# Silu and small vectors in PSUM, the mamba stage rebuilt, expert loads issued one by one

### Which function is being tuned?

```python
x = x + mamba(_layernorm(x))   # in_proj, 4-tap causal conv, silu, dt = softplus(x @ dt_w.T + dt_b),
                               # 4 heads: h = exp(A*dt)*h + dt*B*x ; y = h.C + D*x
                               # layernorm(y)*ln_w + ln_b, times silu(z), @ out_proj.T
x = x + ffn(_layernorm(x))     # shared expert + 8 experts of hidden 512 (silu), all computed for all rows,
                               # weighted by the softmax of the two largest gate logits of a row
x = x + attention(_layernorm(x))  # 16 heads of width 8, low-rank q, k, v, causal softmax
x = x + ffn(_layernorm(x))     # the same expert weights again
```

### What was edited?

The full-precision Silu is written into the PSUM bank that its input came from (`whole`), in place of the SBUF tile `h_f`, and VectorE reads it there; the bank is free for the next unit only when `h_lo` is made. The layernorm's factor (`ln_rs`) and the small vectors of the choice of experts (`top_s`, `top_if`, `top_p`, `picked`) and of the step sizes move to PSUM, and `xn` becomes a `scalar_tensor_tensor`. In the mamba stage the tap weights come from four transposes instead of a load; B and C are plain fp32 products of `xs_t`, and their split operands are gone; the step sizes use `max(v,0) + log(1+u)` with a rounding correction instead of a reciprocal; rows are finished tile by tile. All of `w_hi` is made by ScalarE, in halves, the last four experts between the units of the first expert layer. Experts' loads are issued one at a time, each behind a semaphore of the mamba stage or the first expert layer. The attention weights' small products move behind the mamba output, with 1 and 4 zero products beside them; the 8, 1, 2 and 7 zero products elsewhere in the mamba stage are gone. The output leaves in two halves.

```diff
+        def whole(n, cols):
+            return PS[:, n % RING, cols] if n < UNITS - 1 else h_last[:, cols]
...
+        tap_rows = PS[:, 4, :].rearrange("p (t n) -> p t n", t=TAPS)
+        picks = PS[:, 5, 384:512]
+        top_s, top_if, top_p = (picks[:, 4 * i:4 * (i + 1)].rearrange("p (a b) -> p a b", a=2) for i in range(3))
+        picked = picks[:, 32:32 + C * NE].rearrange("p (c e) -> p c e", c=C)
...
+        def ln_rs(n, c):
+            return PS[:, 4 + c if n == 1 else 3 - c, 511:512]
...
+            sp.dma_start(X[0:P // 2, :, :], x[0:P // 2]).then_inc(s_x, 16)
+            sp.dma_start(front_s[0:P // 2, :], front_w[0:P // 2]).then_inc(s_front, 16)
+            sp.dma_start(latent_s[:, :], latent_w).then_inc(s_aw, 16)
...
+            expert(0)
+            expert(1)
+            sp.wait_ge(s_ab, 1)
+            expert(2)
+            sp.wait_ge(s_dec, 1)
+            expert(3)
+            sp.wait_ge(s_mix, 1)
+            expert(4)
+            sp.wait_ge(s_mix, NH)
+            expert(5)
+            sp.wait_ge(s_gated, C)
+            expert(6)
+            sp.wait_ge(m_xh[0], C)
+            expert(7)
+            sp.wait_ge(m_up[0], 2)
+            expert(8)
...
-                for c in range(C):
                     act.wait_ge(s_ln_lg, C * n + c + 1)
-                    act.activation(ln_rs[:, c:c + 1], ln_lg[:, c:c + 1], ACT.Exp, scale=-0.5).then_inc(s_rs, 1)
+                    act.activation(ln_rs(n, c), ln_lg[:, c:c + 1], ACT.Exp, scale=-0.5).then_inc(s_rs, 1)
...
+                act.activation(lg[:, :, :], u[:, :, :], ACT.Ln, bias=1.0).then_inc(s_lg, 1)
...
-                        act.activation(h_f[:, n % RING, cols], PS[:, n % RING, cols], ACT.Silu)
-                        act.activation(h_hi[:, n % RING, cols], PS[:, n % RING, cols], ACT.Silu).then_inc(m_hi[m], 1)
-
+                        act.activation(h_hi[:, n % RING, cols], PS[:, n % RING, cols], ACT.Silu)
+                        act.activation(whole(n, cols), PS[:, n % RING, cols], ACT.Silu).then_inc(m_hi[m], 1)
+
+                if m == 0:
+
+                    act.wait_ge(s_aw_ps, 3)
+                    act.copy(wa_rep[:, :], PS[:, 2, 0:NSEC * HD]).then_inc(s_wrep, 1)
...
+                    if m == 0 and n in range(3, 3 + 2 * (NE - EARLY)):
+                        round_high(EARLY + 1 + (n - 3) // 2, (n - 3) % 2)
...
-                keep_clock(8, 7)
...
-                keep_clock(1, 7)
-                pe.wait_ge(s_front, 16)
+                pe.wait_ge(s_front, 2 * 16)
+                for t in range(TAPS):
+                    mm = pe.transpose(tap_rows[:, t, :], conv_w_s[:, 0, t:t + 1].broadcast_to((P, P)), eye)
+                mm.then_inc(s_tap_row, 1)
...
-                        pe.wait_ge(s_xs_parts, 2 * (k + 1))
-                        first = (weights * KI + k) * DI + n * P
-                        hi, lo = (w[:, first:first + P] for w in (bc_hi, bc_lo))
-                        pe.matmul(o, hi, xs_hi[:, k, :], start=k == 0, stop=False)
-                        pe.matmul(o, lo, xs_hi[:, k, :], start=False, stop=False)
-                        mm = pe.matmul(o, hi, xs_lo[:, k, :], start=False, stop=k == KI - 1)
...
+                def project(bank, weights, n, place, k):
+
+                    first = (weights * KI + k) * DI + n * P
+                    return pe.matmul(PS[:, bank, place * T:(place + 1) * T], bc_s[:, first:first + P], xs_t[:, k, :],
+                                     start=k == 0 and place == 0, stop=k == KI - 1 and (place == 1 or bank > 0))
...
+                attention_products()
+                keep_clock(1, 0)
+                pe.wait_ge(s_small, 1)
+                pe.matmul(PS[0:HD, 3, 0:HD], av[:, :], w_o_s[:, :], start=True, stop=True).then_inc(s_aw_ps, 1)
+                keep_clock(4, 0)
...
-                keep_clock(7, 1)
...
-                    pe.wait_ge(s_w_lo, n // 2 + 1)
+                    pe.wait_ge(s_w_lo, 2 * (n // 2) + 1)
                     if n >= RING:
-                        pe.wait_ge(m_hi[m], n - RING + 1)
+                        pe.wait_ge(m_lo[m], n - RING + 1)
...
-                    dve.tensor_scalar(xn[:, c, :], X[:, c, :], ln_mv[:, c, 0:1], ln_rs[:, c:c + 1],
-                                      ALU.subtract, ALU.mult).then_inc(s_xn, 1)
+                    dve.scalar_tensor_tensor(xn[:, c, :], X[:, c, :], ln_mv[:, c, 0:1], ln_rs(n, c).broadcast_to((P, D)),
+                                             ALU.subtract, ALU.mult).then_inc(s_xn, 1)
...
+                dve.tensor_scalar(w, u[:, :, :], 1.0, None, ALU.add)
+                dve.tensor_tensor(q[:, :, :], vp[:, :, :], u[:, :, :], ALU.add)
+                dve.drain()
+                dve.scalar_tensor_tensor(n_r, w, -1.0, q[:, :, :], ALU.add, ALU.subtract)
+                dve.wait_ge(s_lg, 1)
+                dve.drain()
+                dve.tensor_tensor(DT, lg[:, :, :], n_r, ALU.subtract)
                 dve.wait_ge(s_ea, 1)
                 dve.drain()
-                dve.tensor_tensor(vpe[:, :, :], vp[:, :, :], per_head, ALU.mult)
-                dve.tensor_scalar(q[:, :, :], w[:, :, :], 1.0, None, ALU.is_equal)
+                dve.tensor_tensor(la[:, :, :], DT, ea[:, :].unsqueeze(1).broadcast_to((P, C, NH)), ALU.mult).then_inc(s_la, 1)
...
-                        dve.tensor_tensor(h_lo[:, n % RING, cols], h_f[:, n % RING, cols], h_hi[:, n % RING, cols].bitcast(F32),
+                        dve.tensor_tensor(h_lo[:, n % RING, cols], whole(n, cols), h_hi[:, n % RING, cols].bitcast(F32),
...
-                dve.tensor_copy(bc_hi, bc_s).then_inc(s_bc_parts, 1)
...
-                    dve.tensor_copy(xs_hi[:, k, :], xs_t[:, k, :]).then_inc(s_xs_parts, 1)
-                    dve.wait_ge(s_xs_parts, 2 * k + 1)
-                    dve.tensor_tensor(xs_lo[:, k, :], xs_t[:, k, :], xs_hi[:, k, :].bitcast(F32),
-                                      ALU.subtract).then_inc(s_xs_parts, 1)
...
+                dve.wait_ge(s_yrs, 1)
                 for c in range(C):
+                    dve.wait_ge(s_ob_ps, c + 1)
+                    dve.tensor_tensor(X[:, c, :], X[:, c, :], PS[:, (4, 7)[c], c * D:(c + 1) * D], ALU.add).then_inc(s_x1, 1)
                     dve.wait_ge(s_o_ps, c + 1)
+                    dve.wait_ge(s_x1, 2 * c + 1)
                     dve.scalar_tensor_tensor(X[:, c, :], PS[:, 5 + c, 0:D], yrs[:, c:c + 1], X[:, c, :],
                                              ALU.mult, ALU.add).then_inc(s_x1, 1)
-                for c in range(C):
-                    dve.wait_ge(s_x1, c + 2)
+                    dve.wait_ge(s_x1, 2 * c + 2)
...
```

More of the change, by code:

```diff
@@ L28, with hybrid_kernel @@
 MASKED = -1e30
-def hybrid_kernel(nc, x, front_w, taps_w, mamba_w, moe_w, latent_w, low_w, w_o_t, out):
+def hybrid_kernel(nc, x, front_w, mamba_w, moe_w, latent_w, low_w, w_o_t, out):
     C, D = x.shape[1], x.shape[2]
@@ L154, in hybrid_kernel @@
         ea = sb("ea", [P, NH], stack=mamba)
-        v, nabs, vp, vpe, u, w, q, wm, rec, rece, lg, lgq, ul, DT, la, AB = (
-            sb(f"dt_{n}", [P, C, NH], stack=mamba)
-            for n in ("v", "nabs", "vp", "vpe", "u", "w", "q", "wm", "rec", "rece", "lg", "lgq", "ul", "DT", "la", "AB"))
+        v_half, v, nabs, vp, q, u, lg, DT_s, la, AB = (sb(f"dt_{n}", [P, C, NH], stack=mamba)
+                                                       for n in ("half", "v", "nabs", "vp", "q", "u", "lg", "DT", "la", "AB"))
         b_t = sb("b_t", [P, KI, T], stack=mamba)
@@ L160, in hybrid_kernel @@
         skip_d = sb("skip_d", [P, KI, P], stack=mamba)
+        turn_w = sb("turn_w", [P, KI, 2 * HEAD], stack=mamba)
         wo_w = sb("wo_w", [P, KI, D], stack=mamba)
@@ L240, in hybrid_kernel @@
         block = ctx.enter_context(nc.Block())
-        ROUND_ON_ACT = range(3, 7)
+        EARLY = 4
         def rows(c):
@@ L266, in down_bank @@
             return DOWN_BANKS[e % len(DOWN_BANKS)]
-        x_rows = PS[:, 5:5 + C, 0:KI * (P + NH)]
+        x_and_steps = PS[:, 5:5 + C, 0:NH * HEAD]
+        x_rows = x_and_steps.rearrange("p c (h e) -> p c h e", h=NH)[:, :, :, 0:HP]
+        v_parts = [x_and_steps[:, :, 2 * HEAD * (k + 1) - NH:2 * HEAD * (k + 1)] for k in range(KI)]
+        w, n_r, DT = (PS[:, 3, T + C * NH * i:T + C * NH * (i + 1)].rearrange("p (c h) -> p c h", c=C) for i in range(3))
+        tap_rows = PS[:, 4, :].rearrange("p (t n) -> p t n", t=TAPS)
[4 more added lines that the diff above has]
+            return PS[:, 4 + c if n == 1 else 3 - c, 511:512]
         turned = PS[:, 6:6 + C, 0:P]
@@ L312, in _, with take_low @@
                                  .broadcast_to((P, (e1 - e0) * T))).then_inc(m_gb[i][m], 16)
-            sp.wait_ge(m_res[1], C)
-            sp.dma_start(out[:, :, :], X[:, :, :]).then_inc(s_out, 16)
-            sp.wait_ge(s_out, 16)
+            sp.wait_ge(m_res[1], 1)
+            sp.dma_start(out[:, 0, :], X[:, 0, :]).then_inc(s_out, 16)
+            sp.wait_ge(s_out, 16 * C)
         @block.gpsimd
         def _(pool):
```

(143 more changed lines are left out.)

188 lines of the change are left out of this document (70 added, 118 removed).

### Where does the old version spend its time?

One profiled execution on the slowest core, in us unless ns is written; L12 is line 12 of the kernel. 1 busy time (PEld: TensorE's weight loads), 2 busy tenths in 40 slices (PEclk: granted clock), 3 DMA queues, 4 the chain that ended last, 5 costly groups with the idle time before them and its releaser, 6 DMA issues.

```text
span 143.8 us, 2366 instructions; the slowest of 8 cores (136.4 to 143.8 us)
## 1 busy us (share of the span) xinstructions
PE 122.9 (85%) x836; PEld 103.3 (72%) x836; DVE 97.7 (68%) x238; ACT 76.0 (53%) x174; POOL 54.4 (38%) x58
## 2 busy tenths in 40 slices
PE   6649948999982896269999999787999899999993
PEld 2237837899840895269999965366776599999992
DVE  3418896933289199993696863799825668688782
ACT  3412537300562447234777824777673689777740
POOL 5308999995059999990000000021630000000000
PEclk9965895555599569977999999999999999999999
DMA  2999995000000000006200000000000000440001
GB/s 90 117 257 324 334 336 236 5 0 0 0 0 0 0 0 7 0 2 203 89 0 5 0 0 0 2 0 7 0 0 5 0 0 1 125 175 0 0 5 36
DMA packets 2908, 8.48 MB, mean 59 GB/s; under 512 B 560, under 2 KB 848, under 8 KB 2896
## 3 DMA queue, kind: packets, MB, share of 16 engines
q1 hardware_dynamic: 2752, 8.06, 18.4%
q10 hardware_dynamic: 144, 0.27, 0.5%
HBM read 8.18 MB, written 0.15 MB: 58 GB/s over the span
## 4 chain that ended last, share of the span: by engine, by line
PE 65%; DVE 19%; ACT 5%; DMA 5%; issue 2%; DVEq 1%; SPq 0%; ACTq 0%
PE PS L812 6%; PE PS L844 6%; PE PS L846 6%; PE PS L845 6%; PE PS L813 6%; PE PS L817 5%; DMA taps_s<-taps_w 5%; PE PS L655 4%; DVE xn L1088 3%; PE PS L673 3%; PE PS L1006 2%; PE PS L723 2%; DVE h_lo L1239 2%; DVE top_p L1266 2%; PE PS L978 2%
## 5 line engine op out<-in xcount | busy, mean ns | idle before, releaser
L1239 DVE TENSOR_TENSOR h_lo<-h_f,h_hi 128x512 fp32r<-128x512 f32 (+1 forms) x38 | 26.3, 701 | 12.1 <-ACT h_hi L534 11.3
L533 ACT ACTIVATE h_f<-PS 128x512 f32<-128x512 f32 (+1 forms) x38 | 22.0, 579 | 17.3 <-PE PS L817 17.3
L844 PE MATMUL PS<-h_hi,w_hi 128*128 128x256 f32 x72 | 20.9, 291 | 2.5 <-DVE h_lo L1239 2.5
L812 PE MATMUL PS<-XH,w_hi 128*128 128x256 f32 x72 | 21.9, 305 | 0.8 <-DVE XH L1231 0.8
L331 POOL TENSOR_TENSOR w_lo<-raw,w_hi 128x1024 fp32r<-128x1024 f32 x9 | 22.0, 2455 | 0.4
L534 ACT ACTIVATE h_hi<-PS 128x512 fp32r<-128x512 f32 (+1 forms) x38 | 21.9, 576 | 0.0
L817 PE MATMUL PS<-XL,w_hi 128*128 128x256 f32 x72 | 21.7, 301 | 0.0
L813 PE MATMUL PS<-XH,w_lo 128*128 128x256 f32 x72 | 21.5, 299 | 0.0
L846 PE MATMUL PS<-h_lo,w_hi 128*128 128x256 f32 x72 | 20.6, 286 | 0.0
L845 PE MATMUL PS<-h_hi,w_lo 128*128 128x256 f32 x72 | 20.6, 286 | 0.0
L844 PEld LDWEIGHTS PS<-h_hi,w_hi 128*128 128x128 f32 x72 | 14.0, 195 | 2.9 <-DVE h_lo L1239 2.9
(11 more groups left out here) (233 smaller groups left out, 245.8 us busy)
## 6 DMA issues: line engine op xcount, KB each, us to landing
raw<-moe_w SPq DMA_DIRECT2D x9, 512.0 KB, 11.3
gates_b<-gates_d SPq DMA_DIRECT2D x2, 768.0 KB, 5.5
mamba_s<-mamba_w SPq DMA_DIRECT2D x1, 662.0 KB, 9.4
gates_b<-gates_d SPq DMA_DIRECT2D x2, 256.0 KB, 3.7
front_s<-front_w ACTq DMA_DIRECT2D x1, 262.0 KB, 3.6
taps_s<-taps_w SPq DMA_DIRECT2D x1, 256.0 KB, 7.3
X<-x SPq DMA_DIRECT2D x1, 128.0 KB, 3.4
out<-X SPq DMA_DIRECT2D x1, 128.0 KB, 1.7
```

Of the source, the lines that this page charges most:

```text
L533: act.activation(h_f[:, n % RING, cols], PS[:, n % RING, cols], ACT.Silu)
L812: pe.matmul(o, hi, XH[:, :], start=True, stop=False)
L844: pe.matmul(o, hi, a_hi, start=h == 0 and i == 0, stop=False)
L1239: dve.tensor_tensor(h_lo[:, n % RING, cols], h_f[:, n % RING, cols], h_hi[:, n % RING, cols].bitcast(F32), ALU.subtract).then_inc(m_lo[m], 1)
```

### What were the times without the change?

| | us |
|---|---|
| time, median of 3 runs | 145.19 (144.08 to 145.94) |
| profiled execution, slowest core (6): span | 143.8 |
| spans of the other seven cores | 136.4 to 142.4 |
| busy on core 6: PE / DVE / ACT / POOL | 122.9 / 97.7 / 76.0 / 54.4 |
| mean granted clock of core 6; of the other cores | 0.881; 0.902 to 0.951 |

### Faster or slower?

Run time went down by 18.1%.

The changed kernel takes 119.09 us (median of 4 runs, 118.33 the lowest) beside 145.17 us on the same chip: a ratio of 0.819, interval 0.809 to 0.829.

The account below looks back on a forecast made before the run. Bounds: a chain of small steps through PE, DVE and ACT until 42 us, then VectorE alone, then the first expert layer, with VectorE apparently delayed by GpSimd. 145.2 - 3.5 - 7 - 5 = 129.7 us; predicted 129.5, range 124.5 to 136.5.

Parts of the forecast that it names:

- The layernorm: Layernorm before the first expert layer: `xn` on two tiles falls from 4.27 to about 0.8 us, 3.5 us off.
- The first expert layer: First expert layer: from 36.3 to about 29.5 us, 2 to 3 above the second for low starting clock; 7 off.
- four experts' rounding: First expert layer: four experts' rounding on ScalarE, a price of the change, expected to fit; no size given.
- The mamba stage: Mamba stage: tap weights 1.5 us off, step sizes 3 off, output rows 1.5 off, fp32 products 1 on; 5 off.
- the step sizes: Mamba stage: `dt_w`, slow beside GpSimd and given a PSUM operand, and the steps after it up to 22.92 us; 3 off.
- the tap weights: Mamba stage: tap weights no longer wait for a load until 8.60 us, 1.5 us off.
- the output rows: Mamba stage: output rows made tile by tile, 1.5 us off.
- the fp32 products: Mamba stage: slower fp32 products for B and C, 1 us on.
- The way to the other side: Mamba stage, first units: longer half clock, roundings delaying Silu, late loads holding `w_lo`; 15 us given back, 147 us; slower 0.03.

### Why was the prediction wrong?

The direction was right, and so was the reason for the layernorm and the first expert layer; the size was not: 15.5 us forecast, 26.1 us measured. The main cause of the measured gain is that VectorE no longer waits for GpSimd's running instruction. The kernel before with only the PSUM operands of the change took 132.14 us, 13.3 us off. The second cause is TensorE's clock, which fell to half behind a wait: with ten zero products in one 2 us wait of TensorE as well the kernel took 127.01 us, 5.1 us more off. The last 7.9 us, down to 119.09 us, are the rest of the change, all of it in the mamba stage, where `xn` starts at 28.35 us and not at 36.95 us.

- **The layernorm, 3.5 us forecast.** Right. From the start of `xn` to the first expert product went from 5.18 to 1.63 us, 3.55 us.
- **The first expert layer, 7 us forecast.** The reason was right, the term too small. It was put at 29.5 us, 2 to 3 us above the second layer, on the ground that the clock is granted low at its start. The layer takes 26.54 us, as long as the second (26.56 us), and the whole 9.8 us come from the operands' place: the kernel before with these alone took 26.55 us there, with GpSimd as busy as ever. The failed premise is that the low clock would stay. It went with the waits for VectorE, those ahead of the layer and those inside it: with the operands alone in PSUM all eight cores have 1.00 from 40 us on, where the kernel before has 0.50 on core 6 in 48 to 52 us. Filling only the wait for `xn` with zero products did not do it: the clock then fell later, inside the layer, which took 36.05 to 37.02 us over the eight cores, as before. That ScalarE takes four experts' rounding there cost nothing, as the forecast had it.
- **The mamba stage, 5 us forecast.** This is the step that failed: 13.6 us in the profiled cores (41.94 to 28.35 us). Of these 5.0 us are the clock (41.94 to 36.95 us with the wait filled, the PSUM operands alone giving nothing here), which the forecast priced nowhere, and 8.6 us are work and waits of VectorE taken out. The forecast counted instructions on the slowest core at their old lengths. On that core the granted clock was 0.50 from 24 to 36 us, behind a wait of TensorE of 2.04 us, and the time of a kernel on eight cores is that of its slowest. In the kernel before, zero products in this wait and in the waits for `xn` were worth 2.6% (ratio 0.974, interval 0.971 to 0.977), about 3.8 us, though they add work; between the medians of all runs it is 4.8 us.
- **The rest of the mamba stage, 8.6 us in the profiled cores.** Half is the steps from `dt_v` to `dt_la` on VectorE, which make the step sizes. In the kernel with PSUM operands and zero products the first `dt_v` comes at 16.43 us and `dt_la` is done at 22.88; after the change at 13.61 and 15.72. That is 2.8 us earlier to begin with, where the forecast had 1.5 us for the tap weights, 4.3 us shorter then, where it had 3 us, and 1.4 us from there to `xn`, where it had 1.5 us for the output rows and took 1 us off for the fp32 products. Of the 4.3 us, 3.5 are two steps: `dt_nabs` and `dt_w` took 1.64 and 2.17 us there, and 0.17 us each after. The forecast gave `dt_w` to its PSUM operand. That reason is wrong: with the small vectors put back into SBUF in the changed kernel the step still takes 0.17 us on all eight cores. GpSimd is idle then, for 5.31 us, since ScalarE makes `w_hi` and B and C are not split. For the rest, ten VectorE steps do the work of sixteen.
- **The fp32 products of B and C, forecast 1 us on top.** Ten of their sixteen records run while VectorE makes the step sizes. The other six stand in the chain that ended last, for 1.3 us between 16.65 and 18.39 us. What they cost in all no run shows: they were not run by themselves, nor were the one-by-one loads and the tap transposes.
- **The way to the other side.** It had fewer zero products lead to longer half clock, and ScalarE's roundings and the late loads hold up the first expert layer. None of it came: TensorE is busy in all of 30 to 57 us, and the clock is 0.998 or more on all cores. The changed kernel without even its last five zero products took 119.73 us, 0.6 us more with overlapping intervals. The clock did fall on four of eight cores then, and made the first expert layer 1.4 to 1.7 us longer on each, so these five do something; the 18 that were taken out of the mamba stage are not missed.

The traces put the low clock behind a wait: the granted clock was 0.50 from 24 us on behind the 2.04 us wait, and 1.00 from 24 to 28 us where it was filled. The Trainium skill, "TensorE: Matmul & The Clock Gate", section "What's actually happening", says that the default state is throttled and that activity releases the throttle; the trace agrees. So the forecast should have asked for each wait which products come behind it.

Three things stay open. The operands and the schedule overlap in the changed kernel: putting the small vectors back into SBUF there gave 120.43 us, too near 119.09 to tell by the times; putting the Silu back gave 122.12 us (ratio 0.842, interval 0.831 to 0.853), which is clear. The parts of the 7.9 us are read from timelines, not from runs that take one of them out. And the cores differ even at full clock: with the waits filled, seven cores of the kernel before have 1.00 from 24 to 40 us, and their `xn` starts anywhere from 32.9 to 36.0 us.

### What carries over to other kernels?

When a small VectorE operation takes ten times its usual length, compare its end with the end of GpSimd's running instruction; if they agree, give it a PSUM operand or move GpSimd's work. Either was enough here: the operand in the first expert layer (36.3 to 26.55 us), GpSimd's idle time in the step sizes (3.81 to 0.34 us for two steps). To tell which of the two did it, put the operand back. On several cores, count a wait of TensorE twice: once itself, and once as the half clock of the work behind it on the core where that lasts longest. A fill of zero products in the wait tells how much of a stage is clock, if the waits further on are watched too: where one of them remains, the clock falls there.

### What did the runs show of the hardware?

- The clock fell behind a TensorE wait of 2.03 to 2.05 us on all eight cores, and how long it stayed down differs from core to core: in the kernel before four cores were back at 1.00 in 28 to 32 us and one only at 40 us. The spans differ by 7.4 us, and by 3.7 us with the waits filled.
- The recorded clock of 1.00 at the start is not the pace. In the kernel after, eight tap products of 256 columns started in 3.5 us (8.04 to 11.52), 0.43 each, and the next four of 256 columns took 0.22 us each, both under a recorded 1.00. In the kernel before the tap products took the same on a core recorded at 0.50 (3.78 us, core 6) and on one at 1.00 (3.69 us, core 5). The eight zero products that opened the kernel before ran at this slow pace too (3.59 us, 0.45 each, where ten put ahead of the state scores took 2.33 us, 0.23 each), and the tap products behind them were no faster than those of the kernel after, which has none in front.
- VectorE and GpSimd lose to each other: with the Silu in SBUF both `h_lo` and `w_lo` grew, by 0.85 and 0.4 us each.
- A VectorE step with all operands in SBUF is not slow by itself: the same step on 8 columns took 2.17 us with GpSimd at work and 0.17 us with GpSimd idle.
